# Decoder layer: splitting tiles 5 to 8 before the second query and key parts, and the first cross-attention product inside the last self-attention turn

### What does this kernel compute?

```python
x = x + attn(layernorm(x))                # softmax(q k^T / 8, causal) v, then @ Wo + bo
x = x + xattn(ctx, ctx, layernorm(x))     # energies masked, softmax(e / 4) v, @ W_out.T + b_out
x = x + ffn(layernorm(x))                 # gelu(x w1 + b1) w2 + b2, shared + top-2 of 8 experts
```

### What was edited?

VectorE gets a prologue order of its own (`prelude_splits`), and tiles move by one slot or more on the other engines. The first batch's context parts and the turns of context and weights move within the last self-attention turn. The product for cross tile 0 is cut in four parts of four matmuls, at the ends of steps 12 to 15 of the last turn; its residual comes between the last two output units on VectorE, and GpSimd's power and its two memsets before its last scaling. The cycle of cross-attention then begins at -1 instead of -2. `ctx_hi` and `ctx_lo` are laid out by batch, so that those of batch 0 lie in memory that the last turn doesn't use.

```diff
-        PREP_AT = {2: 0, 6: 1, 10: 2, 14: 3}
+        PREP_AT = {0: 0, 3: 1, 6: 2, 9: 3}
+        CONTEXT_AT = {1 + 3 * h: h for h in range(UH)}
+        Y_FROM = STEPS - 4
...
         def prelude(tile, slot):      # TensorE and ScalarE
...
             slot(0)
             tile(5)
+            tile(6)
             slot(1)
-            tile(6)
             tile(7)
-            for t in range(TB, EARLY):
-                slot(2 + t - TB)
+            tile(8)
+            slot(2)
+            tile(9)
+            slot(3)
+            tile(10)
+            slot(4)
+            tile(11)
+            for n in range(5, 8):
+                slot(n)
+
+        def prelude_splits(tile, parts):      # VectorE
+
+            for t in range(5):
                 tile(t)
-            slot(6)
-            slot(7)
+            parts(0)
+            for t in range(5, 8):
+                tile(t)
+            parts(1)
+            tile(8)
+            parts(2)
+            tile(9)
+            parts(3)
+            tile(10)
+            tile(11)
+            for n in range(4, 8):
+                parts(n)
...
-            peeled(-2, 2)
+            peeled(-1, 2)
...
+            def inverse_deviation_2(tile):        # GpSimd
+                pool.wait_ge(var2_done, tile.t + 1)
+                pool.tensor_tensor(ln2_r, ln2_var, power[:, 0:1], ALU.pow).then_inc(rstd2_done, 1)
             attention(turn, pool.Fori)
-            scale_turn(TURNS - 1, 1)
-
-            pool.wait_ge(lo_ready, TURNS * QK)
-            pool.wait_ge(o_taken, TURNS * PV_UNITS + FREE)
+            inverse_deviation_2(Tile(None, 0))
             for u in range(2):
                 step(pool.memset(pr[u], 0.0))
             pool.sem_inc(zeros_ready, 1)
+            scale_turn(TURNS - 1, 1)
...
+                    if not next_turn and s in CONTEXT_AT:         # VectorE, last turn
+                        context_low(0, CONTEXT_AT[s])
...
             attention(turn, counted_loop)                         # VectorE
             invert_sums(TURNS - 1, 1)
-            for n in UNIT_BEHIND.values():
-                take_output(TURNS - 1, 1, n)
+            take_output(TURNS - 1, 1, UNIT_BEHIND[0])
             v.wait_ge(rows_in, 64)
             v.wait_ge(ctxT_copied, PREP)
+            first_residual(Tile(None, 0), None)
+            take_output(TURNS - 1, 1, UNIT_BEHIND[1])
...
+                    if not next_turn and s in CONTEXT_AT:         # ScalarE, last turn
+                        if s == min(CONTEXT_AT):
+                            act.wait_ge(lo_ready, TURNS * QK)
+                            act.wait_ge(ctxT_copied, 1)
+                        context_high(0, CONTEXT_AT[s])
...
+                    if not next_turn and s >= Y_FROM:             # TensorE, last turn
+                        if s == Y_FROM:
+                            pe.wait_ge(ctxT_copied, PREP)
+                            pe.wait_ge(w_in, 32)
+                        outputs_product(Tile(None, 0), range((s - Y_FROM) * J // 4, (s - Y_FROM + 1) * J // 4))
+
+            def outputs_product(tile, rows=range(J)):
+
+                if rows[0] == 0:
+                    pe.wait_ge(o_staged[tile.odd], tile.half * 16 + 16)
+                for r in rows:
+                    mm = pe.matmul(acc[1][:, 0:D], oT[tile.odd][:, r, :], wo_sb[:, r, :], start=(r == 0), stop=(r == J - 1))
+                if rows[-1] == J - 1:
+                    mm.then_inc(y_done, 1)
```

### What does the profiler show before the change?

How to read it: one execution, slowest core, us unless ns; L and a number is a source line. 1 busy time by engine, 2 the same in 40 slices (tenths; PEclk the granted TensorE clock), 3 DMA queues, 4 the chain that set the end, 5 groups by cost and what they waited for, 6 DMA issues and landing times.

```text
span 1366.0 us, 28608 instructions
## 1 busy us (share of the span) xinstructions
PE 1267.4 (93%) x9118; PEld 1140.4 (83%) x9118; DVE 1037.9 (76%) x2124; ACT 852.6 (62%) x1950; POOL 500.0 (37%) x537
## 2 busy tenths in 40 slices
PE   4799999999999999999879999999598999999997
PEld 3688888888888888888658888888598999999997
DVE  6677877677777767777768777777657888888878
ACT  3577777777778777777735444445335666666641
POOL 4446776666667766665011000010171000000035
PEclk8899999999999999999989999999799999999999
DMA  6301111110001011100431111111426676666745
GB/s 190 105 17 29 32 32 26 31 42 31 27 31 38 20 31 42 31 28 20 129 97 44 44 44 46 53 32 39 139 101 212 219 228 209 217 218 218 227 135 147
DMA packets 120267, 122.99 MB, mean 90 GB/s; under 512 B 20482, under 2 KB 109078, under 8 KB 120086
## 3 DMA queue, kind: packets, MB, share of 16 engines
q1 hardware_dynamic: 116374, 111.81, 26.4%
q0 software_dynamic: 3840, 10.49, 2.4%
HBM read 93.31 MB, written 28.97 MB: 90 GB/s over the span
## 4 chain that ended last, share of the span: by engine, by line
PE 76%; DVE 8%; ACT 7%; issue 3%; POOL 3%; DMA 2%; SPq 0%; DVEq 0%; ACTq 0%; POOLq 0%
PE sc L1569 11%; PE acc L1485 11%; PE acc L1679 11%; PE acc L1413 8%; PE sc L1466 8%; PE tp L1514 8%; PE acc L1623 4%; PE acc L1652 3%; POOL x_sorted L721 2%; PE sc L1554 2%; ACT arena L1189 2%; PE tp L1632 2%; ACT arena_r L1197 1%; DVE arena_r L826 1%; PE acc L1648 1%
## 5 line engine op out<-in xcount | busy, mean ns | idle before, releaser
L817 DVE TENSOR_REDUCE arena<-sc 128x1 f32<-128x128 f32 (+7 forms) x256 | 192.0, 750 | 74.4 <-PE sc L1469 74.4
L826 DVE TENSOR_TENSOR arena_r<-tp,arena_r 128x512 fp32r<-128x512 f32 (+3 forms) x384 | 201.5, 552 | 43.9 <-ACT arena_r L1197 38.6
L1189 ACT ACTIVATE arena<-sc,arena 128x128 f32<-128x128 f32 (+7 forms) x256 | 190.2, 743 | 24.2 <-DVE arena L817 24.2
L1197 ACT ACTIVATE arena_r<-tp 128x512 fp32r<-128x512 f32 (+3 forms) x384 | 176.5, 492 | 38.5 <-PE tp L1514 32.3
L1466 PE MATMUL sc<-arena_r 128*128 128x512 f32 (+3 forms) x768 | 194.8, 362 | 2.1 <-ACT arena L1189 2.1
L1679 PE MATMUL acc<-arena_r 128*128 128x256 f32 x1488 | 188.2, 287 | 8.7 <-DVE arena_r L1016 8.7
L1329 ACT ACTIVATE arena<-sc,b1T 128x256 f32<-128x256 f32 x248 | 103.9, 471 | 145.2 <-PE sc L1569 134.3
L1679 PEld LDWEIGHTS acc<-arena_r 128*128 128x128 f32 x1488 | 183.2, 194 | 8.8 <-issue 8.8
L1514 PE MATMUL tp<-ident,arena 128*128 128x128 f32 x1152 | 177.3, 280 | 12.8 <-DVE arena_r L826 12.8
L1485 PE MATMUL acc<-arena_r 128*128 128x256 f32 (+1 forms) x1280 | 177.0, 285 | 13.0 <-DVE arena_r L826 7.9
L1485 PEld LDWEIGHTS acc<-arena_r 128*128 128x128 f32 x1280 | 161.9, 191 | 17.2 <-DVE arena_r L826 9.2
(11 more groups left out here) (200 smaller groups left out, 2332.1 us busy)
## 6 DMA issues: line engine op xcount, KB each, us to landing
arena<-in_L_ffn_exp_w_dram SPq DMA_DIRECT2D x23, 1024.0 KB, 5.6
arena<-in_L_ffn_exp_w_dram SPq DMA_DIRECT2D x46, 512.0 KB, 3.8
x_sb<-row_inverses SPq DMA_DIRECT2D x32, 256.0 KB, 3.8
attention_out<-x_sb SPq DMA_DIRECT2D x16, 512.0 KB, 2.7
arena<-attention_out SPq DMA_DIRECT2D x16, 512.0 KB, 4.0
x_sorted<-zero_rows SPq DMA_DIRECT2D x46, 128.0 KB, 2.0
arena<-x_sorted SPq DMA_DIRECT2D x23, 256.0 KB, 3.6
y_sorted<-arena SPq DMA_DIRECT2D x23, 256.0 KB, 5.4
```

Of the source, the lines that this page charges most:

```text
L817: v.tensor_reduce(neg_max[:, s % 2:s % 2 + 1], sc[:, (s % 2) * 1024:(s % 2) * 1024 + n], AX.X, ALU.max, negate=True).then_inc(max_done, 1)
L826: v.tensor_tensor(probT_lo[h][:, t0:t0 + m, at], tp[k][:, 0:m * P].rearrange("p (a b) -> p a b", b=P), probT_hi[h][:, t0:t0 + m, at].bitca ...
L1189: act.activation(prob[s % 2][:, 0:n], sc[:, (s % 2) * 1024:(s % 2) * 1024 + n], ACT.Exp, bias=neg_max[:, s % 2:s % 2 + 1], accum_out=row_s ...
L1197: act.activation(probT_hi[h][:, t0:t0 + m, i % 2 * P:(i % 2 + 1) * P], tp[k][:, 0:m * P].rearrange("p (a b) -> p a b", b=P), ACT.Copy).the ...
```

### What were the times without the change?

| | before |
|---|---|
| median of 3 runs | 1368.64 us |
| the profiled execution, its span | 1367.77 us, 1366.0 us |
| TensorE busy | 1267.4 us (93%) |
| VectorE busy | 1037.9 us (76%) |
| ScalarE busy | 852.6 us (62%) |
| GpSimd busy | 500.0 us (37%) |
| mean granted TensorE clock | 0.977 |

### Did it help?

Faster: a run takes 0.8% less time than it did.

The changed kernel takes 1356.86 us (median of 4 runs, 1356.12 to 1361.29) against 1368.91 us: a ratio of 0.992, with a 95% interval of 0.9908 to 0.9931, so 9.4 to 12.6 us less. The profiled execution happened to be the longest of the four, 1361.29 us, and its span is 6.4 us shorter than that of before.

The account below looks back on a forecast made before the run. The prediction took chains of hand-offs between engines, rather than a full TensorE, to bound the touched stretches. Its terms, -4.5 - 10.3 - 1.5 + 2.5 + 2.3 = -11.5 us, gave 1357.1 us, 8 in 10 between 1352.5 and 1361.5.

Parts of the forecast that it names:

- product in the last turn and ahead of the last unit: Last turn: tile 0's product, 3.5 us at full clock, falls where TensorE is full, then partly idle; 2.3 us more.
- Prologue: Start: splitting tiles 5 to 7 earlier removes TensorE waits of 4.57 and 2.16 us, part coming back; 4.5 us less.
- Hand-over: Behind the last output: product, context's low parts and residual done earlier, queries turn at about 683.3 us; 10.3 us less.
- Clock: After the handover: a shorter gap keeps TensorE's clock higher for the energies and tile 1's product; 1.5 us less.
- Context parts: Last turn: they add about 3 us each on ScalarE, nearly full, and VectorE; counted as 2.5 us more.
- The feared case: Last turn: late loads of tile 0's outputs hold TensorE, delaying every step; 15 us lost against 12 won, 1372 us; slower 0.02.

### Why the total was right and several of its terms were not

The cause of the gain is that two waits of TensorE went, one at each end of self-attention. At the start, tiles 5 to 7 no longer stand behind the query and key parts on VectorE: with the new prologue alone the kernel took 1363.7 us for 1369.4 us. At the end, the variance of the first cross tile is ready before the last output unit ends, with GpSimd free to take its power. That freed 10.3 us behind the last unit, of which the last self-attention turn took 6.4 us for the work moved into it: from the last turn's beginning to cross tile 1, two traces of the changed kernel show 91.75 and 91.57 us for 95.60 us before, a net 3.9 to 4.0 us. By the medians of one chip, 1369.4, 1363.7 and 1358.3 us, the prologue gives 5.7 of 11.1 us and the rest 5.4 us, about half each. The forecast of 1357.1 us met 1356.86 us by errors that cancel:

| term | forecast | traces |
|---|---|---|
| prologue, by the beginning of the last turn | -4.5 us | -5.0 to -7.1 us |
| from the last unit to the turn of the queries | -10.3 us | -10.3 us |
| clock of the first cross products | -1.5 us | about 0 |
| context parts in the last turn | +2.5 us | +4.6 us (5.5 less 0.95) |
| product in the last turn and ahead of the last unit | +2.3 us | +1.8 us (0.9 behind step 12, 0.9 ahead of the unit) |

The right column adds up to -8.9 to -11.0 us. When the changed kernel was measured again it was 11.1 us faster; of the 12.05 us of the first measurement about 1 us stays without a place in the traces.

- **Prologue: mechanism right, term too small.** The forecast counted the two waits of 4.57 and 2.16 us, less the wait for the value parts that would come back. They came as told: 0.70 and 0.56 us, with 3.16 us new at the second value turn. First scores were 5.4 us ahead. In four of six traces with this prologue the lead grew to 6.7 to 7.1 us by the last turn, and in these four the mean clock was 1.00 from 50 to 60 us; in the other two it was 0.83, as before, and the lead was 5.0 and 5.3 us. Whether the new prologue brings the higher clock or the execution does is not shown.
- **Hand-over: size exact, its path not the one that ended last.** The forecast named product, context parts and residual as what lay ahead of the queries. There were two chains: that one, to 689.5 us, and GpSimd's scaling, which waited for the inverses' DMA until 689.4 us and held the power behind it until 692.6 us. The second ended the wait, and the forecast did not name GpSimd's order, so the exact size is partly luck. With GpSimd's old order put back into the changed kernel it took 1371.2 us for 1358.3 us; with GpSimd's new order alone in the kernel before, it took 1369.08 us for 1368.93 us; with the product and residual put back behind the turn it took about 6 us more than the changed kernel, and was no faster than with the new prologue alone. Neither chain shortened alone gives the gain.
- **Clock: failed.** A shorter gap was to spare 1.5 us. The waits left there were of 0.92, 1.02, 0.27 and 1.81 us, and the first energies still ran at the lower of the two levels, 1.2 GHz (in the first trace a mean clock of 0.52 from 686.5 to 690.0 us, for 1.00 in the 2.2 us ahead, in which TensorE was busy 0.41 us; 0.8 to 0.9 us a pair for 0.54 us later), in both traces of the changed kernel as before. And what the product of tile 1 then won was lost again. In four of the eight traces of all kernels, one of the changed kernel among them, it took 3.7 to 4.1 us; in each of these four the clock fell about 2 us behind the reciprocal of tile 0, and from there to the reciprocal of tile 1 it took 17.7 us. In the other four, with the kernel before and the second trace of the changed one, the product took 4.7 to 4.9 us, no fall came, and that stretch took 16.3 us. Why the two go together is not shown. From the turn of the queries to cross tile 1 it is 44.7 and 44.5 us after, 44.6 us before.
- **Context parts: under-sized.** The forecast saw ScalarE nearly full there and charged 2.5 us. What counts is the serial pair: 0.81 us on ScalarE, then 0.86 us on VectorE, which had waited for it, and the next row maximum behind both, four times: VectorE waited 0.78, 0.88, 0.85 and 1.01 us. The clock is not the cause. In the stretch behind the first pair its mean was 0.76 and 0.69 in the two traces of the changed kernel and 1.00 in that with GpSimd's old order, and the turn took 41.08, 41.08 and 41.09 us. With the parts taken out, the turn reached its step 12 5.5 us sooner.
- **The feared case** was that the loads of tile 0's outputs hold TensorE in the last turn. It did not come in the changed kernel, but by little: the load landed 1.2 us ahead of the product. With the context parts taken out of the turn, TensorE reached the product 2.18 us ahead of the load, and the kernel was 1.6 us slower (1359.9 for 1358.3 us), not faster. The context's cost in the turn hid the load.

Behind cross tile 1 the traces of all these kernels differ by up to 3 us (627.8 to 630.6 us to the end) without any difference in their code there. Beside that, the profiled execution of before was 1.1 us under its median and that of after 4.4 us above, so that the two spans differ by 6.4 us and the medians by 12.

### What carries over to other kernels?

Price work moved into a pipelined stage by the chain it is put in, not by the free share of its engines: a pair of parts that one engine makes and the next waits for, 0.81 and 0.86 us here, cost 1.4 us in each of four steps (5.5 us in all). Where a wait ends in an instruction of another engine, look for what stands ahead of it in that engine's program: here a scaling that waited for a DMA held a power of 0.55 us behind it. And judge a change of half a per cent by the same instructions in both traces, stage by stage: totals of single executions carry the clock's luck.

### What did the runs show of the hardware?

Two of VectorE's operations with a scalar were not slowed in part beside GpSimd's multiplication of 128x1024, they lasted as long as it: the mask of 128x154 took 2.40 us before (0.24 us in the changed kernel, away from the scaling), and the multiplication of 128x256, started 0.07 us behind the scaling of 2.34 us, took 2.42 us for 0.35 us. The Trainium skill (SBUF — State Buffer, Who interferes with whom) says that such operations can take a pair of ports that VectorE shares with GpSimd, and that whichever comes second "fully blocks"; the traces agree. Operations that read PSUM kept their length beside such a scaling: a row maximum of 128x640 took 0.83 us beside one in the last turn (0.81 us just ahead of it), and a pair of shifts of 128x308 took 0.86 us, with and without one.

TensorE's clock fell at 713.6 us in one execution of the changed kernel, to a mean of 0.55 for 3.5 us, after 8.2 us in which TensorE was busy 6.71 us; in another, with the same 6.71 of 8.2 us at the same instructions, it did not. The Trainium skill (TensorE: Matmul & The Clock Gate, Part 1) says that how busy the engine has recently been sets the clock, and that one kernel shows different numbers of slow matmuls at its start from run to run. The second is so in mid-kernel too: the product of tile 1 took 3.73 us in one of these executions and 4.86 us in the other. The first these two windows can't tell, their busy time being the same.
